# Depthwise convolution in a four-layer hybrid network: side products moved to the head of a ScalarE iteration, one set of diagonals made an iteration earlier

**Profiler page.** How to read it: one execution, slowest core, us unless ns; L and a number is a source line. 1 busy time by engine, 2 the same in 40 slices (tenths; PEclk the granted TensorE clock), 3 DMA queues, 4 the chain that set the end, 5 groups by cost and what they waited for, 6 DMA issues and landing times. The chain is left out here.

```text
span 30176.6 us, 241177 instructions
## 1 busy us (share of the span) xinstructions
PE 23481.3 (78%) x76374; PEld 11632.4 (39%) x76374; DVE 24695.1 (82%) x22640; ACT 14235.5 (47%) x18039; POOL 19917.7 (66%) x11077
## 2 busy tenths in 40 slices
PE   7888886878887888788778878787888766666666
PEld 3444443333333333333333333333333244434443
DVE  7888887989998999899899989998999755655565
ACT  5666664444444544444445444444444423322332
POOL 5677765777777777777777777777777623322332
PEclk9999998999999999999999999999999877777777
DMA  1000002555555555555555555555555411111111
GB/s 37 14 12 12 14 12 84 155 164 153 154 162 157 153 154 158 160 154 154 164 154 155 153 165 153 154 154 164 153 154 161 127 31 35 32 33 32 34 33 32
DMA packets 1138507, 3272.39 MB, mean 108 GB/s; under 512 B 165447, under 2 KB 179624, under 8 KB 1100581
## 3 DMA queue, kind: packets, MB, share of 16 engines
q1 hardware_dynamic: 1137444, 3259.83, 36.0%
HBM read 2918.80 MB, written 321.13 MB: 107 GB/s over the span
## 5 line engine op out<-in xcount | busy, mean ns | idle before, releaser
L54 POOL TENSOR_TENSOR b_hC<-b_hh,b_Cb 128x784 f32<-128x784 f32 x6144 | 11738.7, 1919 | 4218.0 <-DVE b_hh L1178 3634.8
L1178 DVE TENSOR_TENSOR_SCAN b_hh<-b_dA,PS 128x784 f32<-128x784 f32 x6144 | 10978.6, 1787 | 880.9 <-ACT b_dA L1154 56.9
L50 PE MATMUL PS<-b_hC,ident 128*128 128x512 f32 (+1 forms) x24576 | 9520.6, 510 | 774.7 <-POOL b_hC L54 766.9
L1154 ACT ACTIVATE b_dA<-b_dt,b_Ab 128x784 f32<-128x784 f32 x6144 | 5763.3, 945 | 6312.5 <-DVE b_hh L1178 6118.7
L54 DVE TENSOR_TENSOR PS<-b_dtx,PS 128x784 f32<-128x784 f32 x6144 | 5893.7, 959 | 606.8 <-PE PS L50 602.4
L50 PEld LDWEIGHTS PS<-b_hC,ident 128*128 128x128 f32 x24576 | 4319.8, 195 | 4917.3 <-issue 3142.6
L54 POOL TENSOR_TENSOR a_side_acc<-a_side_acc,a_side_tmp 128x784 f32<-128x784 f32 x1728 | 3234.1, 1877 | 1369.4 <-ACT a_side_tmp L466 1162.9
L50 PE MATMUL PS<-b_stk,b_one 96*128 96x512 bf16 (+1 forms) x8192 | 2162.2, 348 | 2229.0 <-DVE b_hh L1178 1955.8
L64 DVE SCALAR_TENSOR_TENSOR PS<-a_pad,a_ker,PS 128x784 f32<-128x784 f32 x3328 | 3459.4, 1039 | 158.8 <-PE PS L50 38.6
L50 PE MATMUL PS<-a_pad,a_dg 128*128 128x392 f32 x7424 | 2644.9, 513 | 246.9 <-ACT a_o L474 105.3
L50 PEld LDWEIGHTS PS<-b_stk,b_one 96*128 96x128 bf16 x8192 | 582.6, 100 | 4059.3 <-DVE b_hh L1178 3145.9
(11 more groups left out here) (231 smaller groups left out, 28712.5 us busy)
## 6 DMA issues: line engine op xcount, KB each, us to landing
b_Cb<-c_scratch SPq DMA_DIRECT2D x4096, 392.0 KB, 3.5
b_Cb<-c_scratch SPq DMA_DIRECT2D x4096, 196.0 KB, 3.5
x<-out SPq DMA_DIRECT2D x128, 588.0 KB, 4.9
xs_scratch<-b_tA SPq DMA_DIRECT2D x64, 1176.0 KB, 6.0
b_xv<-xs_scratch SPq DMA_DIRECT2D x64, 1176.0 KB, 9.7
y_scratch<-b_yb SPq DMA_DIRECT2D x192, 392.0 KB, 4.2
b_tA<-y_scratch SPq DMA_DIRECT2D x64, 1176.0 KB, 16.4
sz_scratch<-b_tC SPq DMA_DIRECT2D x32, 1176.0 KB, 8.1
```

Source lines behind the costliest of these rows:

```text
L50: return e.matmul(out, lhsT, rhs, start=start, stop=stop, skip_group_check=True)
L54: return e.tensor_tensor(out=out, in0=a, in1=b, op=op)
L1154: e.activation(dA[g % 3][:, :], dtb[g // 16 % 2][:, :], ACT.Exp, scale=Ab[:, o, c_:c_ + 1]).then_inc(S["s_dA"], 1)
L1178: e.tensor_tensor_scan(out=h, data0=a, data1=x, initial=0.0, op0=ALU.mult, op1=ALU.add).then_inc(S["s_scan"], 1)
```

**Timings so far.**

| what | before |
| --- | --- |
| time, median of 3 runs | 30166.51 us (30156.11 to 30175.01) |
| time of the profiled execution | 30178.42 us |
| its span | 30176.6 us |
| busy, share of the span: PE, DVE, ACT, POOL | 78%, 82%, 47%, 66% |
| mean granted TensorE clock, share of full speed | 0.908 |
| one iteration of the convolution, start to start (2045.03 to 2188.39 us) | 143.36 us |

**Reference program.**

```python
rw = softmax(relu(x.mean((2, 3)) @ r_w1.T + r_b1) @ r_w2.T + r_b2)     # (64, 4): expert weights per image
out = silu(bn1(einsum('oc,bchw->bohw', exp_w, x)))                     # 96 -> 576 channels
kern = einsum('be,eckl->bckl', rw, dw_w)                               # a 5x5 kernel per image and channel
out = silu(bn2(depthwise_conv_5x5(out, kern)))
sc = sigmoid(silu(out.mean((2, 3)) @ se_w1.T + se_b1) @ se_w2.T + se_b2)
out = einsum('boc,bchw->bohw', einsum('be,eoc->boc', rw, pw_w), out * sc)   # 576 -> 96 channels
x = x + bn3(out)
```

**Modification.** ScalarE's list for an iteration began with the squeeze's SiLU, then the gates, then the diagonals of tiles 2 and 3, then the side products of tile 3. Now the first two side products of tile 3 stand between the SiLU and the gates, the other five after the gates, and the diagonals of tile 3 behind them. The diagonals of tile 2 are written in the iteration before, as those of tile 11, ahead of that tile's side products and so ahead of the join. The weights of the projection are mixed where they were.

```diff
-            def side(T):
+            def side(T, qs):
...
-                for q in range(SIDE):
+                for q in qs:
...
+            first = range(2 if c is not None else 0)
             if t is not None:
                 e.wait_ge(S["a_fc1"], 1)
                 e.activation(z[:, :], PS[0:RED, 6, 0:2], ACT.Silu, bias=sb1[:, :], scale=1.0 / L).then_inc(S["a_z"], 1)
+            if c is not None:
+                side(3, first)
+            if t is not None:
                 e.wait_ge(S["a_fc2"], 1)
...
-            if c is not None:
-                diag(2)
             for t_ in range(9):
...
                 for T in (t_ + 3,):
-                    if T in convs and T < 11:
-                        diag(T)
                     if T in sides:
-                        side(T)
+                        if T > 3:
+                            diag(T)
+                        side(T, range(first.stop if T == 3 else 0, SIDE))
+                        if T == 3:
+                            diag(T)
...
             def conv(T):
                 b, p = 2 * (T % 3), share(T)[0]
-                e.wait_ge(S["a_diag"], nth(convs, T))
+                if nth(sides, T):
+                    e.wait_ge(S["a_diag"], nth(sides, T))
```

**Effect.** New time over old: 1.0056, so slower.

The changed kernel takes 30338.39 us (median, 30316.93 to 30349.72) against 30162.97 us for the kernel before on the same chips: a ratio of 1.0056, with a 95% interval of 1.0044 to 1.0068. It is slower by 175 us, 0.56%, outside the predicted range.

A forecast was written before the change was run, and what follows sets the result against it. The prediction took the chain from join to join, 143.36 us an iteration, as the bound. Both removed waits lay off it and the added diagonals were hidden, so the sum was 0: 30160 us, within 30115 and 30215.

The forecast's parts named there:

- The chain: Critical path of a 143.36 us iteration: join, VectorE's mixing, taps and gating, projection, TensorE's list, GpSimd's last 30 additions.
- What the change takes away lies off the chain: TensorE's 2.71 us wait and GpSimd's 6 to 7 us earlier start only lengthen later waits around the projection.
- The six diagonals added ahead of the last side products are hidden: Near the iteration's end they cost under 2.15 us of ScalarE time, hidden while GpSimd has a backlog.
- The sum is 0 on the chain: In each of some 31 iterations, the removed waits and added diagonals change the critical path by 0.
- The disturbance of the mixing as a way to the slow side: GpSimd's additions disturbing VectorE's mixing, with a slower projection: 3 us an iteration, 93 us, 30260 us; slower chance 0.08.
- The speed of the projection after a longer idle: TensorE's 10.19 us projection may run slower, or faster by up to 1 us an iteration, 30 us.

**Why the prediction was wrong.**

- **Main cause.** At the start of an iteration VectorE mixes the projection weights with nine multiply-adds. This mixing and GpSimd's additions of the side products stand in each other's way, and the change put them side by side. The mixing went from 4.20 us to 10.92 us on average, ahead of everything that the iteration's end hangs on; with GpSimd's additions held back until the mixing was done, and all else as changed, the kernel took 30067.56 us instead of 30338.39 us. The 5.31 us by which an iteration grew (143.20 to 148.51) are about 6.72 us of mixing, less 0.78 us for the gating product (mixed weights times gates), which no longer met GpSimd, and less 0.59 us for TensorE's matmuls behind them, which went a little faster.
- **The chain.** Right. It was read as: the join (where all engines meet at the end of an iteration), VectorE's mixing, first taps and gating, the projection on TensorE, TensorE's list up to the second expansion, then 30 additions of GpSimd up to the next join. The changed kernel keeps that order: its projection begins 5.94 us later on average (26.67 against 20.73 us after the join), and its iteration is 5.31 us longer.
- **What the change takes away lies off the chain.** Right for both waits. Tile 2's matmuls began 2.8 us earlier and GpSimd's additions 6.9 us earlier, and behind them TensorE (12.12 us instead of 3.35 in the iterations read) and GpSimd (27.88 instead of 14.55) waited longer.
- **The six diagonals added ahead of the last side products are hidden.** Right: GpSimd's last 30 additions still run without a gap, 58.91 us against 58.97.
- **"The sum is 0 on the chain."** This step failed. It looked only for waits that semaphores make, and took VectorE's 4.20 us of mixing as fixed. The mixing's multiply-adds read two tensors from SBUF, and so do the additions: with an addition running, a multiply-add took 1.89 to 2.26 us instead of 0.31 to 0.62. One addition in the mixing cost 1.65 us (with the two early products alone put into the kernel before), five cost 8.1 us (in the changed kernel). The trace of before held two signs of it that were not read. The gating product, which reads two tensors from SBUF too, took 1831 ns beside GpSimd's additions, and 1057 ns in the last iteration, which has no additions. And VectorE's other mixing, that of the convolution's kernels, took 2.21 us in 29 iterations of the loop but 6.89 us in the first, where it ran into GpSimd's additions.
- **The disturbance of the mixing as a way to the slow side.** The mechanism was named, but together with a slower projection it was put at 3 us an iteration and 30260 us, and taken for unlikely (0.08 for slower); the mixing alone grew by 6.72 us (10.92 - 4.20).
- **The speed of the projection after a longer idle.** Thought to move an iteration by up to 1 us the fast way, or, together with the disturbed mixing, by 3 us the slow way; it was faster. In the changed kernel the stretch of 140 matmuls from the projection's start to the second expansion's eviction took 54.53 us on average instead of 55.13. With the additions held back it took 52.69 us, in the iterations read at a granted clock of 0.96 instead of 0.92. Together with a gating product that GpSimd no longer delayed (0.78 us), that is why the change without its collision is 95 us faster than before in the median, not equal to it. So the sum of 0 missed twice: a gain of about 3.2 us an iteration without the collision (143.20 to 139.99), and a loss of 8.5 us with it (139.99 to 148.51), 6.72 us of it in the mixing and 1.84 us in that stretch.

The Trainium skill, in "SBUF — State Buffer", section "Who interferes with whom", says that a VectorE instruction with two SBUF inputs contends with a GpSimd instruction that reads SBUF, because the second input comes through an interface that the two share, and that one with at most one SBUF input outside the two-port modes doesn't. The traces agree on both sides. The mixing was held up as told above; VectorE's taps (the multiply-adds of the convolution), which read one tensor from SBUF and one from PSUM, took 49.61 / 46 = 1.08 us each in a stretch of the kernel before with GpSimd at work for most of it, and 11.78 / 11 = 1.07 us in one with GpSimd idle for most of it:

```profile
2065.63 11.78 DVE L64 SCALAR_TENSOR_TENSOR PS<-a_pad,a_ker,PS 128x784 f32<-128x784 f32 x11
...
2121.38 49.61 DVE L64 SCALAR_TENSOR_TENSOR PS<-a_pad,a_ker,PS 128x784 f32<-128x784 f32 x46
```

What stays open is why the granted clock differs. Over the stretch above it is 0.96 or 0.97 on average in the three other kernels that were run, 0.92 before and 0.93 in the changed kernel. The three are the changed kernel with the additions held back (30067.56 us), the kernel before with the two early products alone (30107.35 us) and the changed kernel without its early products, so with the moved diagonals alone (30077.79 us). TensorE's idle time ahead of the projection doesn't order them: 3.35 us at 0.92 (before), 5.43 us at 0.96 (additions held back), 2.19 us at 1.00 (early products alone). No run took the clock apart by itself. How much can go with it shows in the kernel before: the first iteration of its loop was granted 1.00 in the stretch and lasted 139.52 us, the other 29 were granted 0.91 or 0.92 and lasted 143.33 us on average.

The gain over the kernel before is therefore not a sure one. With the additions held back one execution of seven took 30172.61 us, and with the moved diagonals alone two of eight took 30181.08 and 30185.81 us, all three at a mean granted clock of 0.909 over the program instead of 0.912 to 0.914. The loss by the collision doesn't hang on this: the fastest execution of the changed kernel took 30316.93 us.

**What to carry to other kernels.**

Before moving GpSimd work earlier, list what VectorE does in the stretch where it will land, and look at where each operand lies. Here the VectorE instructions that read two tensors from SBUF ran in turns with GpSimd's, one for one, so a short chain on the critical path took nearly three times its length (12.30 instead of 4.20 us), while the taps, which accumulate in PSUM, took 1.08 us beside GpSimd's additions and 1.07 us without. An engine that gains slack is best made to wait until that short chain is through, since a later start cost nothing here: with GpSimd's additions held back from 3.04 to 6.24 us after the join, the mixing took 4.20 us again and an iteration 139.99 us.

**What the runs showed of the hardware that had not been expected.**

With both queues full neither engine starved: multiply-add and addition took turns, and the bill went almost wholly to VectorE. Its 96-wide multiply-add went from 0.31 to 1.93 us, while GpSimd's additions followed each other every 2.01 us beside the mixing and every 58.91 / 30 = 1.96 us without it. The small instruction pays the length of the large one.

The granted clock changed from one iteration to the next without any change in the work. In the changed kernel, stretches of the same 140 matmuls from the projection to the second expansion were granted 0.90 to 0.97 in different iterations, most often 0.90, 0.92 or 0.96, and then took about 55.9, 54.9 and 52.7 us.
